# Two-layer graph attention with residual and normalisation: which mask steps the DMA turns, when their masks are made, and where the first residuals are read

### What is the reference?

```python
def layer0(x, inlayer2, adj, W, b, w1, b1, w2, b2):
    h = inlayer2 @ W.T + b
    logits = (h @ w1 + b1)[:, None] + (h @ w2 + b2)[None, :]
    coefs = softmax(leaky_relu(logits, 0.01) - 1e9 * (1 - (adj > 0)), axis=-1)
    return coefs @ x

def layer1(x, adj, W, a):
    h = x @ W
    e = leaky_relu((h @ a[:128])[:, None] + (h @ a[128:])[None, :], 0.2)
    return elu(softmax(where(adj > 0, e, -1e12), axis=1) @ h)

x = layernorm(x + layer0(x, ...))
x = layernorm(x + layer1(x, adj, ...))
```

### What was edited?

The list of steps turned by DMA goes from 9 steps (every second from 7 to 23) to 7 (every third from 8 to 26). ScalarE makes masks only at the chunks that TensorE turns: two chunks of that kind ahead, and right behind it all chunks that follow and are turned by DMA. The residual of blocks 0 to 3 is read by VectorE from the x that already lies in SBUF, and is no longer loaded again; x and the features change places in their part of `mask_t`, the buffers for DMA turning move to its end, and waits guard the parts that are now written later.

```diff
--- before.py
+++ after.py
@@ -69,7 +69,7 @@
 
     LAG = 16
 
-    BY_DMA = (7, 9, 11, 13, 15, 17, 19, 21, 23)
+    BY_DMA = (8, 11, 14, 17, 20, 23, 26)
     TO_TURN = 4
 
     ctx = ExitStack()
@@ -131,8 +131,8 @@
         def early(group):
             return mask_t[:, group, :, :].rearrange("p a b -> p (a b)")
 
-        feat = early(3)[:, 0:TILES * D].rearrange("p (t d) -> p t d", d=D)
-        x_in = early(3)[:, TILES * D:2 * TILES * D].rearrange("p (t d) -> p t d", d=D)
+        feat = early(3)[:, TILES * D:2 * TILES * D].rearrange("p (t d) -> p t d", d=D)
+        x_in = early(3)[:, 0:TILES * D].rearrange("p (t d) -> p t d", d=D)
         feat_t = early(2)[:, 0:3 * BLOCK]
 
         def small(k, n=1):
@@ -153,7 +153,7 @@
         terms = small(24, 28)
 
 
-        to_turn = early(3)[:, 2 * GROUP:4 * GROUP].bitcast(f8).rearrange("p (b c) -> p b c", b=TO_TURN)
+        to_turn = early(3)[:, 6 * GROUP:8 * GROUP].bitcast(f8).rearrange("p (b c) -> p b c", b=TO_TURN)
 
 
         late = adj_in[:, :, :, :].rearrange("p s k c -> p (s k c)").bitcast(fp32)
@@ -284,6 +284,8 @@
 
         CONSTS = 5
 
+        X_BLOCKS = 4
+
         TURNED = (0, 1)
         BY_TENSOR = (0,)
         BY_VECTOR = (1, 2, 3, 4, 5, 6, 7)
@@ -370,6 +372,8 @@
                 g, q = divmod(step, BLOCKS)
                 at = of_kind(n)
                 sp.wait_ge(mask_made, 2 * n + 2)
+                if g == GROUPS - 1:
+                    sp.wait_ge(filled_made, BLOCKS // 2)
                 sp.dma_start_transpose(mask_t[:, g, q, u * BLOCK:(u + 1) * BLOCK].bitcast(b16).rearrange("p (i r) -> p i r", r=P),
                                         to_turn[:, at % TO_TURN, :].bitcast(b16)).then_inc(dma_turned[at % TO_TURN], 16)
 
@@ -510,7 +514,7 @@
             def fill_late(e):
 
                 pool.wait_ge(fill_made, e - BLOCKS + 3)
-                pool.wait_ge(resid_loaded[e % 2], 16 * (e // 2 + 1))
+                pool.wait_ge(resid_loaded[e % 2], 16 * ((e - X_BLOCKS) // 2 + 1))
                 tiles = flat(rows[e % 2][:, :, :])
                 G.tensor_tensor(tiles, tiles, relu_pos[e % 2], ALU.add).then_inc(filled_made, 1)
 
@@ -594,6 +598,8 @@
                 at = of_kind(n)
                 act.wait_ge(mask_turned, at + 1)
                 if n == 2 * (GROUPS - 1) * BLOCKS:
+                    act.wait_ge(filled_made, BLOCKS // 2)
+                if n == 2 * STEPS - 4:
                     for b in range(TO_TURN):
                         act.wait_ge(dma_turned[b], 16 * (2 * len(BY_DMA) // TO_TURN + (b < 2 * len(BY_DMA) % TO_TURN)))
                 A.activation(mask_t[:, g, q, u * BLOCK:(u + 1) * BLOCK], turned[at % 2][:, :], ACT.Copy).then_inc(mask_stored, 1)
@@ -650,10 +656,9 @@
                               ).then_inc(r_loaded[seg % 2], 16)
 
             def load_resid(e):
-                if e >= 2:
-                    act.wait_ge(normed_stored[e % 2], 16 * (e // 2))
-                    act.wait_ge(scores_made, 2 * (e - 1))
-                    act.wait_ge(sum_added, K * (e - 1))
+                act.wait_ge(normed_stored[e % 2], 16 * (e // 2))
+                act.wait_ge(scores_made, 2 * (e - 1))
+                act.wait_ge(sum_added, K * (e - 1))
                 act.dma_start(flat(rows[e % 2][:, :, :]), x_v[e]).then_inc(resid_loaded[e % 2], 16)
 
             def keep_agg(e):
@@ -707,6 +712,17 @@
                     A.activation(values[:, t, 1:D], tiles[:, s, 1:D], ACT.Copy, scale=factor_b[1][:, t:t + 1])
                 A.activation(values[:, K * b:K * b + K, 0], factor_b[1][:, K * b:K * b + K], ACT.Copy).then_inc(values1_ready, 1)
 
+            def make_next(n):
+
+                by_tensor = [m for m in range(CHUNKS) if not by_dma(m)]
+                at = of_kind(n) + 2
+                if at < len(by_tensor):
+                    m = by_tensor[at]
+                    make_mask(m)
+                    while m + 1 < CHUNKS and by_dma(m + 1):
+                        m += 1
+                        make_mask(m)
+
             store_mask(2)
             store_mask(3)
             make_mask(4)
@@ -714,8 +730,7 @@
             for n in range(4, CHUNKS):
                 if not by_dma(n):
                     store_mask(n)
-                if n + 2 < CHUNKS:
-                    make_mask(n + 2)
+                    make_next(n)
                 g, at = divmod(n, 2 * BLOCKS)
                 if n == 11:
                     make_r0()
@@ -725,8 +740,6 @@
                     keep_w1_t()
                 if n == 14:
                     load_r(1)
-                if n in (15, 16):
-                    load_resid(n - 15)
                 if g >= 2 and at == 2:
                     store_r1(g - 2)
                 if g >= 1:
@@ -742,10 +755,12 @@
                         normalise(2 * g - 1)
                     if at == 13:
                         make_factors(2 * g - 2)
-                        load_resid(2 * g)
+                        if 2 * g >= X_BLOCKS:
+                            load_resid(2 * g)
                     if at == 15:
                         make_factors(2 * g - 1)
-                        load_resid(2 * g + 1)
+                        if 2 * g >= X_BLOCKS:
+                            load_resid(2 * g + 1)
             for b in range(BLOCKS - 2):
                 make_values1(b)
             store_r1(GROUPS - 2)
@@ -956,12 +971,23 @@
                 got = misc[e % 2][:, :].rearrange("p (s d) -> p s d", d=D)
                 dve.wait_ge(agg_turned, e + 1)
                 V.tensor_scalar(empty[:, :], got[:, :, 0], 0.0, None, ALU.is_equal).then_inc(empty_made, 1)
-                dve.wait_ge(resid_loaded[e % 2], 16 * (e // 2 + 1))
+                if e < X_BLOCKS:
+                    resid = x_in[:, K * e:K * e + K, :]
+                    if e < 2:
+                        dve.wait_ge(x_block_loaded[e], 16)
+                    else:
+                        dve.wait_ge(x_loaded[0], 16)
+                        dve.wait_ge(normed_stored[e % 2], 16 * (e // 2))
+                        dve.wait_ge(sum_added, K * (e - 1))
+                        dve.wait_ge(scores_made, 2 * (e - 1))
+                else:
+                    resid = tiles
+                    dve.wait_ge(resid_loaded[e % 2], 16 * ((e - X_BLOCKS) // 2 + 1))
                 dve.wait_ge(mean_ready, 1)
                 dve.wait_ge(empty_made, e + 1)
                 V.tensor_tensor(den[:, :], got[:, :, 0], empty[:, :], ALU.add).then_inc(den_made, 1)
                 for s in range(K):
-                    ins = V.scalar_tensor_tensor(tiles[:, s, :], mean_row[:, :], empty[:, s:s + 1], tiles[:, s, :],
+                    ins = V.scalar_tensor_tensor(tiles[:, s, :], mean_row[:, :], empty[:, s:s + 1], resid[:, s, :],
                                                  ALU.mult, ALU.add)
                 ins.then_inc(filled_made, 1)
                 dve.wait_ge(den_made, e + 1)
```

### Where does the old version spend its time?

How to read it: one execution, slowest core, us unless ns; L and a number is a source line. 1 busy time by engine, 2 the same in 40 slices (tenths; PEclk the granted TensorE clock), 3 DMA queues, 4 the chain that set the end, 5 groups by cost and what they waited for, 6 DMA issues and landing times.

```text
span 509.0 us, 4843 instructions
## 1 busy us (share of the span) xinstructions
PE 488.1 (96%) x1375; PEld 233.1 (46%) x1375; DVE 428.9 (84%) x870; ACT 232.5 (46%) x414; POOL 135.9 (27%) x107
## 2 busy tenths in 40 slices
PE   7899999999999899999999999999999999999991
PEld 4545544444444344454444444444444444444440
DVE  5799788989777997699977999899979999699434
ACT  3878756686666666657762321023102201013132
POOL 1199994123001420013202442013101130021111
PEclk9999999999999899999999999999999999999996
DMA  8999999999999989988530010101020001001100
GB/s 307 387 385 387 369 303 330 340 336 342 345 346 282 376 260 339 329 296 284 193 124 3 0 41 0 43 0 41 21 63 0 21 23 41 0 1 42 41 21 21
DMA packets 63144, 90.14 MB, mean 177 GB/s; under 512 B 22089, under 2 KB 22670, under 8 KB 63118
## 3 DMA queue, kind: packets, MB, share of 16 engines
q1 hardware_dynamic: 58672, 81.47, 49.5%
q10 hardware_dynamic: 4446, 8.36, 5.1%
HBM read 80.87 MB, written 4.23 MB: 167 GB/s over the span
## 4 chain that ended last, share of the span: by engine, by line
PE 80%; DMA 8%; DVE 6%; ACT 2%; issue 1%; SPq 1%; POOL 0%; POOLq 0%; DVEq 0%; ACTq 0%
PE acc L1276 74%; DMA mask_t<-mask_t 5%; PE turned L1193 3%; DVE weights L937 3%; DMA adj_in<-in_adj_dram 2%; DMA mask_t<-in_x_dram 2%; ACT mask_t L577 1%; PE misc L1307 1%; PE acc L1258 1%; DVE weights L941 1%; SPq L406 1%; PE misc L1295 1%; SPq L364 0%; DVE rows L972 0%; DVE rows L964 0%
## 5 line engine op out<-in xcount | busy, mean ns | idle before, releaser
L1276 PE MATMUL acc<-weights,values 128*128 128x512 f32 x736 | 330.2, 596 | 4.7 <-DVE weights L937 3.8
L1276 PEld LDWEIGHTS acc<-weights,values 128*128 128x128 f32 x736 | 135.3, 191 | 157.0 <-issue 145.1
L941 DVE SCALAR_TENSOR_TENSOR weights<-r_rows,factor_t,mask_t 128x1024 f32<-128x1024 f32 x136 | 176.2, 1328 | 20.5 <-PE acc L1276 17.1
L1276 PE MATMUL acc<-mask_t,values 128*128 128x512 f32 x272 | 119.0, 592 | 0.0
L583 ACT ACTIVATE mask<-adj_in 128x1024 fp8e4<-128x1024 int32 x92 | 92.4, 1048 | 7.7 <-DMA adj_in<-in_adj_dram 6.2
L1276 PEld LDWEIGHTS acc<-mask_t,values 128*128 128x128 f32 x272 | 51.4, 190 | 63.1 <-issue 59.1
L937 DVE SCALAR_TENSOR_TENSOR weights<-r_rows,factor_t,mask_t 128x1024 f32<-128x1024 f32 x48 | 63.7, 1371 | 17.2 <-DMA mask_t<-mask_t 12.9
L493 POOL TENSOR_TENSOR rstd<-variance,half_neg 128x4 f32<-128x4 f32 x16 | 28.7, 1791 | 168.2 <-DVE variance L1014 143.7
L941 DVE SCALAR_TENSOR_TENSOR mask_t<-r_rows,factor_t,mask_t 128x1024 f32<-128x1024 f32 x44 | 57.2, 1343 | 2.2 <-PE acc L1276 2.2
L599 ACT ACTIVATE mask_t<-turned 128x512 f32<-128x512 f32 x46 | 27.4, 595 | 67.7 <-PE turned L1193 66.1
L671 ACT ACTIVATE adj_in<-adj_in,shift_n,rstd 128x128 f32<-128x128 f32 x28 | 11.5, 482 | 74.3 <-DVE shift_n L1018 74.3
(11 more groups left out here) (164 smaller groups left out, 246.3 us busy)
## 6 DMA issues: line engine op xcount, KB each, us to landing
adj_in<-in_adj_dram SPq DMA_DIRECT2D x128, 512.0 KB, 7.0
mask_t<-in_L_gnn_inlayer_dram SPq DMA_DIRECT2D x8, 256.0 KB, 4.7
r_rows<-r_dram ACTq DMA_DIRECT2D x4, 512.0 KB, 7.9
rows<-in_x_dram ACTq DMA_DIRECT2D x8, 256.0 KB, 6.3
x_dram<-rows ACTq DMA_DIRECT2D x8, 256.0 KB, 4.7
adj_in<-x_dram SPq DMA_DIRECT2D x8, 256.0 KB, 2.7
out_dram<-adj_in ACTq DMA_DIRECT2D x7, 256.0 KB, 2.0
mask_t<-in_x_dram SPq DMA_DIRECT2D x3, 512.0 KB, 8.3
```

The source lines that it names most:

```text
L941: V.scalar_tensor_tensor(place_of(n), r_rows[:, seg % 2, :], factor_t[layer][:, jt:jt + 1], mask_bytes(g, q, k, 0, GROUP), ALU.max, ALU.mu ...
L1276: ins = mm(acc[seg % 2][b][:, :], values[:, jt, :], place_of(n)[:, b * BLOCK:(b + 1) * BLOCK], start=jt == 0, stop=jt == TILES - 1)
```

### How long did it take before?

| | before |
|---|---|
| median of three runs | 509.41 us |
| the profiled execution's own time | 511.0 us |
| span of the profiled execution | 509.0 us |
| PE, busy | 488.1 us (96%) |
| DVE, busy | 428.9 us (84%) |
| ACT, busy | 232.5 us (46%) |
| POOL, busy | 135.9 us (27%) |
| mean granted TensorE clock | 0.989 |
| moved by DMA | 90.14 MB |

### What did the forecast say?

The prediction took TensorE to bound the kernel from 20 to 260 us. From 509.4 us it took off 5.6 us recoverable and added 1.8 us of turnings, giving 505.6 us; it took 505.4, range 502 to 509.5.

### Did it help?

The kernel now needs 1.4% more time.

The changed kernel took 518.79 us in the median of six runs (517.42 to 520.72), the kernel before 512.03 us in the median of its six (508.23 to 515.5): a ratio of 1.0139, 95% interval 1.0086 to 1.0191. It is slower, by about 7 us or 1.4%. Ratios and their intervals go by runs in the chip's fast state alone, the medians in us by all runs, so a ratio is not the quotient of two medians. The profiled execution took 517.42 us and its span is 515.6 us.

The account below looks back on a forecast made before the run.

Parts of the forecast that it names:

- What could be won: TensorE's two gaps and the slow clock behind the longer one: 1.2 + 2.5 + 1.95 = 5.6 us recoverable.
- two gaps of TensorE, 1.2 and 2.5 us: At 108 to 112 us and around 172 us, where VectorE waited for DMA-turned masks before adding the residual; both recoverable.
- 1.95 us of slow clock: Behind the longer gap, around 172 us: 16 matmuls take 8.83 us instead of 6.88, counted as recoverable.
- the longest landing of a turning by DMA: Worst case in the chain of waits for a mask turned by DMA to land, put at 8.84 us.
- What is added: Two more steps, so four more chunks, turned by TensorE at 0.45 us each: 1.8 us on the bounding engine.
- has the room for four more stores: ScalarE was said to have room to store the four extra TensorE-turned masks; no time was added for it.
- ScalarE's wait for the first segment's end: In layer 0's second segment, the two DMA-turned masks would be made ahead of this wait; no separate size given.
- the forecast's sum of 505.6 us: Whole kernel: 509.4 less 5.6 us recoverable plus 1.8 us added turnings; 505.4 us was then taken as forecast.
- the starting point: Time of the kernel before from which the prediction counted, 509.4 us in its sum.
- The way to slower that was named: Masks in a row wait for adjacency, turnings land late in three segments, 4.4 us each plus 1.8 us: 518.8 us.
- The residual read in place: Blocks 0 to 3: 1 MB fewer DMA loads and fewer ScalarE waits, neither on the path; given nothing.

### Why was the prediction wrong?

The prediction was 505.4 us, from 509.41 us; the kernel took 518.79 us against 512.03 us, and slower where it said slightly faster.

The main cause of the measured outcome is the order of ScalarE's work. The change makes the masks of up to three chunks in a row, six activations and 6.1 us, in front of short pieces that other engines wait for: the copy of a finished accumulator (0.58 us), and the normalising of a block (1.6 us), on which GpSimd, then VectorE and in the end TensorE wait. TensorE stood still for 7.8 us in the loop of layer 0, in four gaps, against 3.8 us before; one of the four, 1.69 us, is a copy behind a single mask, and goes all the same when the copy is put first. With the old order alone put back the kernel took 510.35 us (0.996 of the time before, 0.9919 to 1.0); with the masks still in a row and only those short pieces moved ahead of them it took 508.86 us (0.9943, 0.9906 to 0.9979). The change itself stood at 1.0139. With the old list of steps, the residual in place and the masks in a row it took 520.6 us (1.0185, 1.012 to 1.0249); with the same list and residual and the old order, 509.34 us (0.9985, 0.9948 to 1.0023).

Point by point:

- What could be won. The prediction read two gaps of TensorE, 1.2 and 2.5 us, and 1.95 us of slow clock behind them as the effect of masks that the DMA turned late. Those waits did vanish, 12.9 us to none on VectorE, and these two gaps are gone too. As a sum that held but for a small part: 16 products that take 8.83 us behind the gap take 7.13 us at full clock, so the slow clock was worth 1.7 us and not 1.95. That the earlier masks are what wins it is not shown. With the residual read in place alone, list and order as before, the two gaps were 0.8 and 0.7 us with no slow clock behind them, and the loop of layer 0 took 225.4 us, against 229.4 before and 224.8 with everything changed and the short pieces first. The prediction also called 8.84 us the longest landing of a turning by DMA in the chain of waits; the chain has one of 9.68 us.
- What is added. Four more chunks turned by TensorE, 1.8 us: the profile has 200 transposes for 184. That held as well.
- Where it failed. The prediction said that ScalarE "has the room for four more stores" and counted it as a gain that the masks are made ahead of ScalarE's wait for the first segment's end. It asked when each mask would be ready and whether TensorE gets its weights, and never what stands behind the masks in ScalarE's order. ScalarE is busy 46% of the span in the kernel before and had room on average; at 84 us it had none. The term left out is new gaps of 7.8 us and the slow clock behind the longest of them, 3.03 us up to 90.94: the granted clock was 0.86 from 88 to 92 us and 0.71 from 92 to 96, the four turnings of the accumulator took 1.12 us where they take 0.44, and eight products 4.62 us where they take 3.44, 1.9 us in all. As an estimate, the forecast's sum of 505.6 us, with 7.8 and 1.9 added and the starting point corrected by 2.5 us, gives 517.8 us.
- In-order engines. In the changed kernel's trace ScalarE took its activations around 84 us in the program's order, and the 0.58 us copy went neither ahead of nor between the masks, although with the copy moved ahead of them it could run at 83.86 us. By the Trainium skill, "TensorE: Matmul & The Clock Gate", section "Architectural detail: the array is 16× 32×32, not 1× 128×128", ScalarE's and VectorE's queues are strictly first in, first out. By that rule the copy cannot pass masks that stand ahead of it in the queue, and the trace agrees: it ran at 90.31 us behind the masks, and at 83.86 us where the program had it ahead of them.
- The way to slower that was named gave 518.8 us, next to what was measured, but by another mechanism: masks that wait for their adjacency and turnings that land late. The trace has no wait of VectorE for a mask turned by DMA. Its waits for masks turned by TensorE and stored by ScalarE came to 6.9 us in five places, but they came to the same 6.9 us in five places in the kernel with the short pieces first, which lost nothing. ScalarE's waits for adjacency came to 3.0 us between 20 and 280 us in pieces of 0.7 us at most, against 4.1 us before. The nearness of the two numbers proves nothing.
- The residual read in place was given nothing. By itself it moved the time by nothing that the runs can tell (0.9985, 0.9948 to 1.0023), but in its one profile the loop of layer 0 was 4.0 us shorter than before and VectorE's waits for masks turned by DMA were 5.8 us instead of 12.9. So "nothing" may be too little.
- The starting point. 509.41 us was the median of three runs that spread over 7 us; with 25 runs the kernel before stands at 511.88 us. This alone sets the forecast 2.5 us too low. With the short pieces put first the kernel is 3.0 us below the time before, where the sum gave 3.8. That is near in size, and may be luck in part, since the residual alone stands 2.5 us below by the same medians.

What stays open: whether the three masks in a row are worth anything once the short pieces go first. The two repaired kernels, 0.9943 and 0.996, can't be told apart by their intervals, and neither can the residual in place alone, 0.9985; the shorter list is not shown to be worth anything either. A row of masks with the residual loaded as before was not run.

### What carries over to other kernels?

When work is moved ahead on an in-order engine, look at what it moves in front of: list the short pieces behind it and who waits for each, and compare the length of the new run of work with the slack of the tightest of them. An engine's share of busy time says nothing on this; an engine that is half idle held up the bounding one with 6 us in one piece. Put short pieces that others wait for first and the early work behind them.

### What did the runs show of the hardware?

- The granted clock of TensorE fell behind short gaps, to the lower of its levels (1.2 instead of 2.4 GHz). In the kernel before it was 0.67 from 172 to 176 us, behind a gap of 2.46 us; in the change 0.71 from 92 to 96 us, behind one of 3.03 us, and it stayed at 1.00 behind gaps of 1.38, 1.68 and 1.69 us. With masks in a row and the old list it was 0.70 from 60 to 64 us, behind a gap of 4.08 us, and 0.50 from 124 to 128 us, behind one of 2.98 us, but 1.00 behind one of 2.43 us. The length of the gap alone does not decide it: with the old order put back it fell to 0.50 from 20 to 22 us, behind a gap of 2.14 us in the start of the kernel, where shorter ones had come before.
- A wait does not have to be next to its cause: the normalising that came late at 118.72 us held up TensorE until 123.01 us, by way of GpSimd and VectorE, and TensorE's row of waits names VectorE's weights, though VectorE was waiting for GpSimd's root there and not for a mask.
- The kernel before spreads over 507.62 to 517.24 us in 25 runs on one chip, nearly 2%, and the time goes with the mean granted clock: 0.983 to 0.988 in the runs above 513 us, 0.992 to 0.994 in those below 509 us. A change of half a per cent needs many runs.
